# A value bias moved from TensorE's product of ones to GpSimd, and a running maximum taken every fourth step

## The chip, the core and the metric

The kernel runs on one core of a Trainium2 chip. The metric is device time in microseconds (us), the whole launch of one program. A core has TensorE (PE in the rows; its weight loads are PEld), VectorE (DVE), ScalarE (ACT), GpSimd (POOL) and SyncE (SP, which here only issues DMAs). The engines run their own instruction lists in order and meet only at semaphores.

## The reference, cut to what matters

The whole program is a two-layer block (attention over a long context, a mixture of experts, a scan, a second mixture). The change touches one stage only: the projection of the context to keys and values.

```python
kv = (cond @ Wkv + bkv).reshape(1, -1, 2, H, hd)   # cond: 24000 x 256, H = hd = 16
k, v = (kv[:, :, 0], kv[:, :, 1])
k = _fq_sym(k, axis=-1)      # scale per key and head: max|k| / 127, then round
v = _fq_sym(v, axis=2)       # scale per head and column, over all 24000 keys
```

So the values need, beside the bias, one maximum of |v| per column over all keys, before they can be rounded. The stage finds that maximum and stores the unrounded values to memory; the next stage rounds them.

## The kernel before, in words

The stage is `keys_and_values`. Its 24000 keys are cut into 192 tiles of 125 (`KT`), four tiles to a generation `n` (`GEN`, `NGEN` = 48). Each engine has a hand-written program, a Python loop that unrolls to a fixed list; nothing is scheduled by a planner. In a generation:

- **TensorE** projects four tiles. For each tile it first multiplies a 3-row matrix of ones by the bias split into three bf16 parts (line 438, once for the keys in `ps_k` and once for the values in `ps_v`), then adds the two halves of the product with the weights (line 440, f32). Between the tiles stand "pieces" (line 482: the first head's scores against the key rows, of generation n-4), and transposes of the key parts (line 457, of generation n-3). A piece waits for one of two score banks (`s_free`, line 481).
- **VectorE** handles a generation in two halves p = 0, 1. A half has three or four maxima over the pieces (line 528), the maximum of |k| per key and head (576), the maximum of |v| over the generation's four tiles for half of the columns (`value_top`, 545), the key scale (582), the rounding of the half before (514; after p = 1 of a generation it releases GpSimd through `kr_ready`), the reciprocal (588), the running maximum of the values (`value_max`, 551: `v_amax` = max of `v_amax` and `v_top`), and the scaled keys (592). `value_top` works one generation behind.
- **ScalarE** copies the values out of PSUM into `vb` (641), casts the key parts (687, 691) and copies the transposed rows (659).
- **GpSimd** splits the rounded keys into three parts: line 624, then 619 (of the generation before), then 629, then four small instructions (612 to 615) for the key scales.
- **SyncE** loads the context (402) and, after each second generation, stores the values `vb` (418) once `v_ready` is given.

`vb` has two buffers of two generations. Every twelfth generation has extra transposes of the scales (471).

Of the kernel before, what the change touches and what calls it, by code (L numbers as in the profile page):

```python
# [7 lines left out]
BATCH, SEQ, DIM = 16, 56, 256  # L8
# [4 lines left out]
P = 128  # L13
# [5 lines left out]
KT = 125  # L19
# [11 lines left out]
TBATCH = 48  # L31
NBATCH = NKEY // (KT * TBATCH)
# [25 lines left out]
def build(nc, t):  # L58
# [265 lines left out]
    def keys_and_values():  # L324
# [6 lines left out]
        bkv = sbuf(st, "bkv", [PARTS, 2 * DIM])  # L331
        bias_rest = sbuf(st, "bias_rest", [PARTS, 2 * DIM])
        bias_part = [sbuf(st, f"bias_part{i}", [PARTS, 2 * DIM], bf16) for i in range(PARTS)]
        bias = sbuf(st, "kv_bias", [PARTS, 2 * DIM], bf16)
        ones = sbuf(st, "kv_ones", [PARTS, KT], bf16)
# [8 lines left out]
        v_top = sbuf(st, "v_top", [KT, DIM])  # L344
# [11 lines left out]
        wkv_landed, bkv_landed, bias_ready = (semaphore(n) for n in ("wkv_landed", "bkv_landed", "kv_bias_ready"))  # L356
        cx_ld, cx_free = ([semaphore(f"{n}{u}") for u in range(3)] for n in ("cx_ld", "cx_free"))
        k_full, k_free, v_full, v_free = (semaphore(n) for n in ("k_full", "k_free", "v_full", "v_free"))
        v_ready, v_kept, v_out, v_seen = semaphore("v_ready"), semaphore("v_kept"), two("v_out"), semaphore("v_seen")
        scale_step, x_done, top_done = (semaphore(n) for n in ("scale_step", "x_done", "top_done"))  # L360
# [39 lines left out]
        def sp_program():  # L400
# [5 lines left out]
            sp.dma_start(bkv[:, :], bcast(t["L0_xattn_bkv"], PARTS)).then_inc(bkv_landed, 16)  # L406
# [16 lines left out]
        def pe_program():  # L423
            def project(n, p, piece):
# [77 lines left out]
        def dve_program():  # L502
# [33 lines left out]
            def columns(half):  # L536
                return v_top[:, half * P:(half + 1) * P], v_amax[:, half * P:(half + 1) * P]

            def value_top(n, half):

                if half == 0:
                    dve.wait_ge(v_kept, 1).then_inc(v_kept, -1)
                lo, heads = n % 2 * GEN, slice(half * HEADS // 2, (half + 1) * HEADS // 2)
                vg = vb[n // 2 % 2][:, heads, lo:lo + GEN, :].rearrange("p h t d -> p h d t")
                dve.tensor_reduce(columns(half)[0].rearrange("p (h d) -> p h d", d=HDIM), vg, axis=AX.X,
                                  op=ALU.max, apply_absolute_value=True).then_inc(top_done, 1)

            def value_max(n, half):
# [20 lines left out]
            for m in range(2 * NGEN):  # L569
# [19 lines left out]
                if n > 0:  # L589
                    value_max(n - 1, p)  # L590
# [1429 lines left out]
```

## Time and profile before

| | us |
|---|---|
| median of 3 runs | 5059.32 (5058.8 to 5062.23) |
| the profiled execution | 5057.85 |
| its span on the core | 5056.6 |
| the stage `keys_and_values` inside it | from about 68 to 792 |

The profile's rows count from the start of the span. The 1.25 us around the span belong to the launch. A matmul's row says when it began and when its last result is modelled to land, so rows of successive matmuls overlap: the step from one start to the next is what the engine is held for. In a timeline row the columns are start, duration, engine, line, operation, names and shapes, the count of merged instructions, and in brackets how long the engine was idle before and what ended that. A releaser such as "PEq L481" or "DVEq L527" is the wait that stands on that line of the engine's own program.

### The profile page before, as it was taken

The page shows a single profiled execution, that of the slowest core. Times are in us where ns is not written, and L with a number is a line of the kernel's source. Part 1 is how long each engine was busy: PE and PEld are TensorE (multiplying, and loading weights), DVE is VectorE, ACT ScalarE, POOL GpSimd, SP SyncE. Part 2 cuts the span into 40 slices and gives each one's busy share as a digit, 9 for nine tenths or more (in the row PEclk, how much of TensorE's full clock was granted, in tenths as well). Part 3 has the DMA queues.
Part 4 walks back from the last instruction along what each step waited for, and adds up shares of the span by engine and source line. Part 5 has one row for each costly group of instructions (what it writes and reads, how often), then busy time and mean ns, then how long its engine had stood idle before and what let it go on. Part 6 is the DMA issues. An engine that isn't in the chain of part 4 may idle for free. (4 is left out here: it accounts for less than half of the span.)

```text
span 5056.6 us, 167656 instructions
## 1 busy us (share of the span) xinstructions
PE 4802.4 (95%) x53945; PEld 2031.1 (40%) x53945; DVE 4131.4 (82%) x7118; ACT 3909.0 (77%) x6649; POOL 3559.4 (70%) x3867
## 2 busy tenths in 40 slices
PE   4999997999999999999999999999999999887979
PEld 3666652333333333333333333333333333324645
DVE  5888886989899898989898989989898989773242
ACT  1555445999999999999999999999999999881101
POOL 1555555888888888888888888888888888751000
PEclk8999997999999999999999999999999999998989
DMA  2545542111111111111111111111111111432000
GB/s 65 155 147 159 153 136 64 30 32 33 31 31 32 32 32 33 30 33 33 31 33 33 29 34 32 29 32 33 31 32 33 31 32 35 151 115 84 35 1 8
DMA packets 222834, 269.97 MB, mean 53 GB/s; under 512 B 34294, under 2 KB 202766, under 8 KB 221249
## 3 DMA queue, kind: packets, MB, share of 16 engines
q1 hardware_dynamic: 168641, 205.48, 14.7%
q10 hardware_dynamic: 53376, 53.76, 3.4%
q8 instruction: 492, 8.06, 0.7%
q14 instruction: 325, 2.66, 0.2%
HBM read 174.64 MB, written 82.97 MB: 51 GB/s over the span
## 5 line engine op out<-in xcount | busy, mean ns | idle before, releaser
L1295 ACT ACTIVATE e<-ps_sweep,sk 125x448 f32<-125x448 f32 x6144 | 3500.3, 632 | 225.0 <-ACTq L1294 121.2
L1328 DVE TENSOR_REDUCE unit_max<-ps_sweep 128x1 f32<-128x500 f32 x5040 | 3033.9, 670 | 266.9 <-DVEq L1327 255.0
L1557 POOL TENSOR_SCALAR r<-e 125x896 f32<-125x896 f32 x2976 | 2779.2, 949 | 589.2 <-POOLq L1556 525.1
L1026 PE MATMUL ps_sweep<-q,k 54*128 54x448 bf16 x5760 | 1864.3, 354 | 7.6 <-PEq L1016 1.4
L1081 PE MATMUL ps_av<-e,zt 126*17 126x224 f32 x24576 | 1709.2, 353 | 0.0
L1057 PE MATMUL ps_sweep<-k,q 48*128 48x500 bf16 x5040 | 1556.6, 378 | 25.1 <-PEq L1056 22.2
L1076 PE MATMUL ps_av<-r,vt 125*16 125x224 f16 x12288 | 852.2, 267 | 25.4 <-PEq L1067 13.5
L1057 PEld LDWEIGHTS ps_sweep<-k,q 48*128 48x128 bf16 x5040 | 316.6, 94 | 1068.2 <-issue 1062.7
L1026 PEld LDWEIGHTS ps_sweep<-q,k 54*128 54x128 bf16 x5760 | 530.4, 93 | 520.0 <-issue 409.8
L1081 PEld LDWEIGHTS ps_av<-e,zt 126*17 126x17 f32 x24576 | 627.6, 96 | 1.0 <-issue 0.5
L1076 PEld LDWEIGHTS ps_av<-r,vt 125*16 125x16 f16 x12288 | 299.8, 85 | 715.8 <-issue 715.6
L624 POOL TENSOR_TENSOR kq<-kparts,k_scale 125x1024 f32<-125x1024 bf16 x48 | 96.7, 2015 | 347.3 <-POOLq L618 244.2
L1748 ACT ACTIVATE gate<-ps_sweep 128x448 f32<-128x448 f32 (+1 forms) x74 | 40.2, 543 | 325.9 <-ACTq L1747 325.9
L528 DVE TENSOR_REDUCE unit_max<-ps_first 128x1 f32<-128x500 f32 x336 | 221.3, 672 | 74.9 <-DVEq L527 71.6
L1688 PE MATMUL ps_sweep<-hT,gu_w 128*128 128x448 f32 (+1 forms) x592 | 257.0, 558 | 3.5 <-PEq L1726 3.5
L440 PE MATMUL ps_k<-wkv,cx 128*125 128x256 f32 x768 | 252.4, 411 | 0.0
L1759 DVE TENSOR_TENSOR weighted<-ps_sweep,gate 128x448 f32<-128x448 f32 (+1 forms) x74 | 46.2, 624 | 242.1 <-DVEq L1758 242.1
L641 ACT ACTIVATE vb<-ps_v 125x512 f32<-125x512 f32 x96 | 57.2, 596 | 240.9 <-ACTq L639 240.9
L440 PE MATMUL ps_v<-wkv,cx 128*125 128x256 f32 x768 | 233.0, 386 | 0.0
L1573 POOL TENSOR_SCALAR vt<-vr 125x192 f16<-125x192 f32 x256 | 226.6, 885 | 0.5 <-POOLq L1571 0.3
L659 ACT ACTIVATE krows<-ps_krows 128x1000 bf16<-128x1000 bf16 x192 | 183.5, 1006 | 54.6 <-ACTq L658 54.5
L1565 POOL TENSOR_TENSOR vr<-vr,v_inv 125x192 f32<-125x192 f32 x256 | 155.4, 607 | 7.6 <-issue 7.3
(239 smaller groups left out, 2992.3 us busy)
## 6 DMA issues: line engine op xcount, KB each, us to landing
k_rows<-krows ACTq DMA_DIRECT2D x48, 1000.0 KB, 7.7
k<-k_rows SPq DMA_DIRECT2D x408, 93.8 KB
k<-k_rows SPq DMA_DIRECT2D x120, 281.2 KB
cx<-in_ctxT SPq DMA_DIRECT2D x48, 500.0 KB, 4.1
v_raw<-vb SPq DMA_DIRECT2D x24, 1000.0 KB
vr<-v_raw SPq DMA_DIRECT2D x128, 187.5 KB
cb<-in_ctxT SPq DMA_DIRECT2D x16, 1500.0 KB, 6.1
gu_w<-in_gu SPq DMA_DIRECT2D x5, 1536.0 KB, 11.0
```

What stands on the lines that cost most here:

```text
L440: last = [pe.matmul(ps[:, i, :], cx[u][:, c, tile], wkv[:, c, lo:lo + DIM], start=False, stop=(c == NC - 1)) for ps, lo in halves]
L528: top = dve.tensor_reduce(unit_max[:, b, n:n + 1], ps1[(n * NQB + b) % 2][:, 0:GK], axis=AX.X, op=ALU.max)
L659: copied = act.activation(rows[u][:, :, i * KT:(i + 1) * KT], pst[copied_turns.next()][:, :, 0:KT], ACT.Copy)
L1026: pe.matmul(score_bank(i, g, False)[:, 0:HALF], k2[u][:, i * KT:i * KT + P], q2[y][:, g * HALF:(g + 1) * HALF], start=True, stop=True, til ...
L1057: pe.matmul(ps[:, 0:SB], q1[y][rows, b * QB:(b + 1) * QB], k1[u][rows, at * SB:(at + 1) * SB], start=True, stop=True, tile_position=(ROWS1 ...
L1076: pe.matmul(psav[c:c + HDIM, lo:hi], vt[u][:, i + s, :], words[:, g, 2 * lo:2 * hi:2], start=False, stop=False, skip_group_check=True, til ...
L1081: last = pe.matmul(psav[c:c + WIDE, lo:hi], zt[u][0:ONES_ROW + 1, i + s, :], e[(i + s) % SLOTS][0:ONES_ROW + 1, g, lo:hi], start=False, st ...
L1295: act.activation(e[i % SLOTS][0:KT, g, :], score_bank(i, g, both)[0:KT, 0:HALF], ACT.Exp, scale=sk[u][:, i:i + 1]).then_inc(e_wrote, 1)
L1328: top = dve.tensor_reduce(unit_max[:, b, j * NPIECE + at:j * NPIECE + at + 1], ps[:, 0:SB], axis=AX.X, op=ALU.max)
L1557: pool.tensor_scalar(r[i % SLOTS][:, :, :], e[i % SLOTS][0:KT, :, :], 1.0, HALFWORD, ALU.mult, ALU.add)\
L1573: pool_done(pool.tensor_scalar(vt[u][:, tiles, :], vr[:, tiles, :], ROUND, ROUND, ALU.add, ALU.subtract))
L1688: last = pe.matmul(ps[0:n, 0:HALF], ffn.gu_w[:, x, at:at + n], hT[:, c, g * HALF:(g + 1) * HALF], start=(c == 0), stop=(c == NC - 1))
```

## The change

TensorE's product of ones now makes the bias of the keys only; the values' matmul starts with the weights. GpSimd gets a new instruction per generation, `add_bias(n)`: 125 x 1024 f32, `vb` = `vb` + the bias broadcast over the four tiles. It waits for ScalarE's copy (`v_kept`) and releases VectorE's `value_top` (`v_biased`); `v_ready`, the store's release, moves from ScalarE to GpSimd, behind the add of each odd generation. VectorE no longer updates `v_amax` in each half generation: `value_top` writes into one of four slots of `v_tops`, and each fourth generation a reduction over five slots (four new ones and the running one) makes the new running maximum. SyncE issues one more load at the start (the values' bias, broadcast to 125 partitions); the preparation of the key bias shrinks from 512 to 256 columns.

```diff
@@ pe project
-                        for ps, lo in halves:
-                            pe.matmul(ps[:, i, :], ones[:, :], bias[:, lo:lo + DIM], start=True, stop=False)
+                        pe.matmul(psk[m % 2][:, i, :], ones[:, :], bias[:, :], start=True, stop=False)
                         for c in range(NC):
-                            last = [pe.matmul(ps[:, i, :], cx[u][:, c, tile], wkv[:, c, lo:lo + DIM], start=False,
-                                              stop=(c == NC - 1)) for ps, lo in halves]
+                            last = [pe.matmul(ps[:, i, :], cx[u][:, c, tile], wkv[:, c, lo:lo + DIM],
+                                              start=(c == 0 and lo > 0), stop=(c == NC - 1)) for ps, lo in halves]
@@ dve value_top, value_max
-                    dve.wait_ge(v_kept, 1).then_inc(v_kept, -1)
+                    dve.wait_ge(v_biased, 1).then_inc(v_biased, -1)
...
+                top = v_tops[:, 1 + n % TOPS, half * P:(half + 1) * P].rearrange("p (h d) -> p h d", d=HDIM)
+                dve.tensor_reduce(top, vg, axis=AX.X, op=ALU.max, apply_absolute_value=True).then_inc(top_done, 1)
+
+            def value_seen(n, half):
                 dve.wait_ge(top_done, 1).then_inc(top_done, -1)
-                top, most = columns(half)
-                dve_done(dve.tensor_tensor(most, most, top, ALU.max))
+                if n % TOPS == TOPS - 1:
+                    cols = slice(half * P, (half + 1) * P)
+                    lo, to = ((0, TOPS + 1), (1, 0))[n // TOPS % 2]
+                    most = v_amax[:, cols] if n == NGEN - 1 else v_tops[:, to, cols]
+                    tops = v_tops[:, lo:lo + TOPS + 1, cols]
+                    dve_done(dve.tensor_reduce(most, tops.rearrange("p s c -> p c s"), axis=AX.X, op=ALU.max))
@@ pool
+            def add_bias(n):
+                pool.wait_ge(v_kept, 1).then_inc(v_kept, -1)
+                lo = n % 2 * GEN
+                x = vb[n // 2 % 2][:, :, lo:lo + GEN, :]
+                added = pool.tensor_tensor(
+                    x, x, bv[:, :].rearrange("p (h o d) -> p h o d", h=HEADS, o=1).to_broadcast([KT, HEADS, GEN, HDIM]),
+                    ALU.add)
+                if n % 2 == 0:
+                    added.then_inc(v_biased, 1)
+                else:
+                    pool_done(added)
+                    pool.sem_inc(v_biased, 1)
+                    pool.sem_inc(v_ready, 1)
...
+            pool.wait_ge(bv_landed, 16).then_inc(bv_landed, -16)
             for n in range(NGEN):
                 q4, r4 = by_head(kq[n % 2]), by_head(rest[n % 2])
+                add_bias(n)
                 pool.wait_ge(kr_ready, 1).then_inc(kr_ready, -1)
@@ act values_kept
-                    if n % 2 == 1:
-                        act.sem_inc(v_ready, 1)
```

On TensorE, one tile of a generation and the piece behind it; before:

```order
L438 MATMUL ps_k<-kv_bias,kv_ones 125x256
L438 MATMUL ps_v<-kv_bias,kv_ones 125x256
L440 MATMUL ps_k<-wkv,cx 125x256
L440 MATMUL ps_v<-wkv,cx 125x256
L440 MATMUL ps_k<-wkv,cx 125x256
L440 MATMUL ps_v<-wkv,cx 125x256
L482 MATMUL ps_first<-krows,q 128x500 [waits s_free]
```

The same tile in the changed kernel (lines 442 and 444 are the former 438 and 440, 486 the former 482):

```order
L442 MATMUL ps_k<-k_bias,k_ones 125x256
L444 MATMUL ps_k<-wkv,cx 125x256
L444 MATMUL ps_v<-wkv,cx 125x256
L444 MATMUL ps_k<-wkv,cx 125x256
L444 MATMUL ps_v<-wkv,cx 125x256
L486 MATMUL ps_first<-krows,q 128x500 [waits s_free]
```

One of six matmul rows of each tile is gone; the order of the others and the waits of the piece stay.

On GpSimd, the end of one generation's work and the start of the next, in the changed kernel (647, 640 and 652 are the former 624, 619 and 629; 619 to 622 the former 612 to 615):

```order
L619 CAST t_parts<-k_inv 125x4x16
L620 TENSOR_TENSOR t_rest<-k_inv,t_parts 125x64 [waits pool_wrote]
L621 CAST t_parts<-t_rest 125x4x16 [waits pool_wrote]
L622 TENSOR_TENSOR t_parts<-t_rest,t_parts 125x4x16 [waits pool_wrote]
L628 TENSOR_TENSOR vb<-vb,bv 125x16x64 [waits pool_wrote,v_kept]
L647 TENSOR_TENSOR kq<-kparts,k_scale 125x1024 [waits pool_wrote,kr_ready]
L640 TENSOR_TENSOR kparts<-krest,kparts 125x4x16x16 [waits mid_ready]
```

Line 628 is new; before, the multiplication (now 647) stood right behind the last small instruction.

On VectorE, p = 0 of a generation in which the five slots are reduced, in the changed kernel (583, 589, 518, 595 and 599 are the former 576, 582, 514, 588 and 592):

```order
L583 TENSOR_REDUCE k_amax<-ps_k 125x32 [waits k_full]
L547 TENSOR_REDUCE v_tops<-vb 125x128 [waits v_biased]
L589 TENSOR_SCALAR k_scale<-k_amax 125x2x16 [waits scale_step]
L518 TENSOR_SCALAR kparts<-k_scaled 125x2x256
L532 TENSOR_REDUCE unit_max<-ps_first 128x1 [waits s_full]
L595 RECIPROCAL k_inv<-k_scale 125x32 [waits scale_step]
L558 TENSOR_REDUCE v_tops<-v_tops 125x128 [waits top_done]
L599 TENSOR_TENSOR k_scaled<-ps_k,k_inv 125x512 [waits dve_wrote,scale_step]
```

Line 558 stands where line 551 stood, but in one generation of four only, and the wait of `value_top` is now on GpSimd's `v_biased`.

## Rows read from the trace of the kernel before

**Rows 1.** The page: busy time of each engine.

```profile
PE 4802.4 (95%) x53945; PEld 2031.1 (40%) x53945; DVE 4131.4 (82%) x7118; ACT 3909.0 (77%) x6649; POOL 3559.4 (70%) x3867
```

**Rows 2.** Steady and draining stretch: PE, PEld, DVE, ACT, POOL busy, PEclk, DMA, GB/s.

```profile
133.00:743.00 610.00, 595.40 (x3459) 388.10 (x3459) 510.72 (x906) 308.40 (x353) 346.24 (x302) 0.99 0.50 150
743.00:792.00 49.00, 31.69 (x168) 15.73 (x167) 29.12 (x46) 20.90 (x22) 16.21 (x15) 0.55 0.41 129
```

**Rows 3.** Timeline, TensorE, one tile and the piece behind it.

```profile
414.14 0.32 PE L438 MATMUL ps_k<-kv_bias,kv_ones 3*125 3x256 bf16 x1
414.30 0.27 PE L438 MATMUL ps_v<-kv_bias,kv_ones 3*125 3x256 bf16 x1
414.50 0.70 PE L440 MATMUL ps_k<-wkv,cx 128*125 128x256 f32 x2
...
416.68 0.37 PE L482 MATMUL ps_first<-krows,q 48*128 48x500 bf16 x1 [0.20 <-PEq L481]
```

**Rows 4.** Timeline, GpSimd and one ScalarE row, one generation.

```profile
412.84 2.02 POOL L624 TENSOR_TENSOR kq<-kparts,k_scale 125x1024 f32<-125x1024 bf16 x1 [5.21 <-POOLq L618]
...
414.81 2.18 POOL L619 TENSOR_TENSOR kparts<-krest,kparts 125x1024 bf16<-125x1024 f32 x1
...
416.95 2.13 POOL L629 TENSOR_TENSOR krest<-kq,kparts 125x1024 f32<-125x1024 f32 x1
...
417.72 1.91 ACT L659 ACTIVATE krows<-ps_krows 128x1000 bf16<-128x1000 bf16 x2 [0.51 <-ACTq L658]
...
420.88 0.50 POOL L615 TENSOR_TENSOR t_parts<-t_rest,t_parts 125x64 bf16<-125x64 f32 x1 [0.18 <-POOLq L99]
...
426.59 2.01 POOL L624 TENSOR_TENSOR kq<-kparts,k_scale 125x1024 f32<-125x1024 bf16 x1 [5.21 <-POOLq L618]
```

**Rows 5.** Timeline, VectorE, the same generation.

```profile
407.38 0.24 DVE L551 TENSOR_TENSOR v_amax<-v_amax,v_top 125x128 f32<-125x128 f32 x1
...
410.04 0.68 DVE L528 TENSOR_REDUCE unit_max<-ps_first 128x1 f32<-128x500 f32 x1 [0.88 <-DVEq L527]
...
411.24 1.00 DVE L545 TENSOR_REDUCE v_top<-vb 125x128 f32<-125x512 f32 x1
...
412.25 0.41 DVE L514 TENSOR_SCALAR kparts<-k_scaled 125x512 bf16<-125x512 f32 x1
...
413.43 1.57 DVE L551 TENSOR_TENSOR v_amax<-v_amax,v_top 125x128 f32<-125x128 f32 x1
```

**Rows 6.** Groups by line and form: count, busy us, mean ns.

```profile
L545 DVE TENSOR_REDUCE v_top<-vb 125x128 f32<-125x512 f32 x96 | 97.4, 1014 | 0.1
...
L551 DVE TENSOR_TENSOR v_amax<-v_amax,v_top 125x128 f32<-125x128 f32 x96 | 85.0, 885 | 0.4
...
L576 DVE TENSOR_REDUCE k_amax<-ps_k 125x32 f32<-125x512 f32 x96 | 65.4, 681 | 17.5 <-DVEq L575 17.5
```

**Rows 7.** Two VectorE lines of the stage: duration ns min/median/max.

```profile
L582 DVE TENSOR_SCALAR k_scale<-k_amax x96: 181/203/1747, 88.5 to 747.5; 125x32 f32<-125x32 f32 x96
L514 DVE TENSOR_SCALAR kparts<-k_scaled x96: 406/418/2406, 94.0 to 750.8; 125x512 bf16<-125x512 f32 x96
```

**Rows 8.** Timeline, GpSimd, first and fourth generation while the stage fills.

```profile
99.76 2.09 POOL L624 TENSOR_TENSOR kq<-kparts,k_scale 125x1024 f32<-125x1024 bf16 x1 [97.89 <-POOLq L623]
...
132.80 2.01 POOL L624 TENSOR_TENSOR kq<-kparts,k_scale 125x1024 f32<-125x1024 bf16 x1 [4.10 <-POOLq L618]
```

**Rows 9.** Timeline of the drain, after the last projection.

```profile
749.09 0.50 POOL L615 TENSOR_TENSOR t_parts<-t_rest,t_parts 125x64 bf16<-125x64 f32 x1 [0.18 <-POOLq L99]
...
751.12 1.00 DVE L545 TENSOR_REDUCE v_top<-vb 125x128 f32<-125x512 f32 x1
...
752.27 1.27 DVE L551 TENSOR_TENSOR v_amax<-v_amax,v_top 125x128 f32<-125x128 f32 x1
...
754.86 0.82 DVE L551 TENSOR_TENSOR v_amax<-v_amax,v_top 125x128 f32<-125x128 f32 x1
...
756.86 0.57 PE L482 MATMUL ps_first<-krows,q 48*128 48x500 bf16 x1 [6.24 <-PEq L481]
```

More of the change, by code:

```diff
@@ L31 @@
 TBATCH = 48
+TOPS = 4
 NBATCH = NKEY // (KT * TBATCH)
@@ L330, in keys_and_values @@
         wkv = sbuf(st, "wkv", [P, NC, 2 * DIM])
[L331 to L335, printed above, removed]
+        bk = sbuf(st, "bk", [PARTS, DIM])
+        bv = sbuf(st, "bv", [KT, DIM])
+        bias_rest = sbuf(st, "bias_rest", [PARTS, DIM])
+        bias_part = [sbuf(st, f"bias_part{i}", [PARTS, DIM], bf16) for i in range(PARTS)]
+        bias = sbuf(st, "k_bias", [PARTS, DIM], bf16)
+        ones = sbuf(st, "k_ones", [PARTS, KT], bf16)
         cx = [sbuf(st, f"cx{u}", [P, NC, GK]) for u in range(3)]
@@ L343, in keys_and_values @@
         rows = [sbuf(st, f"krows{u}", [P, NBLK, GK], bf16) for u in range(2)]
-        v_top = sbuf(st, "v_top", [KT, DIM])
+        v_tops = sbuf(st, "v_tops", [KT, TOPS + 2, DIM])
         q0 = sbuf(st, "q0", [HROWS, TOK], bf16)
@@ L355, in keys_and_values @@
         s_full, s_free, t_copied, t_out = (semaphore(n) for n in ("s_full", "s_free", "t_copied", "t_out"))
-        wkv_landed, bkv_landed, bias_ready = (semaphore(n) for n in ("wkv_landed", "bkv_landed", "kv_bias_ready"))
+        wkv_landed, bk_landed, bv_landed, bias_ready = (
+            semaphore(n) for n in ("wkv_landed", "bk_landed", "bv_landed", "k_bias_ready"))
         cx_ld, cx_free = ([semaphore(f"{n}{u}") for u in range(3)] for n in ("cx_ld", "cx_free"))
@@ L359, in keys_and_values @@
         v_ready, v_kept, v_out, v_seen = semaphore("v_ready"), semaphore("v_kept"), two("v_out"), semaphore("v_seen")
+        v_biased = semaphore("v_biased")
         scale_step, x_done, top_done = (semaphore(n) for n in ("scale_step", "x_done", "top_done"))
@@ L405, in sp_program @@
             load_ctx(0)
-            sp.dma_start(bkv[:, :], bcast(t["L0_xattn_bkv"], PARTS)).then_inc(bkv_landed, 16)
+            sp.dma_start(bk[:, :], bcast(t["L0_xattn_bkv"][0:DIM], PARTS)).then_inc(bk_landed, 16)
+            sp.dma_start(bv[:, :], bcast(t["L0_xattn_bkv"][DIM:2 * DIM], KT)).then_inc(bv_landed, 16)
             load_ctx(1)
@@ L534, in maximum @@
                     dve.sem_inc(rows_used, 1)
[L536 to L537 removed]
             def value_top(n, half):
                 if half == 0:
[L542 removed]
+                    dve.wait_ge(v_biased, 1).then_inc(v_biased, -1)
                 lo, heads = n % 2 * GEN, slice(half * HEADS // 2, (half + 1) * HEADS // 2)
                 vg = vb[n // 2 % 2][:, heads, lo:lo + GEN, :].rearrange("p h t d -> p h d t")
[L545 to L548 removed]
+                top = v_tops[:, 1 + n % TOPS, half * P:(half + 1) * P].rearrange("p (h d) -> p h d", d=HDIM)
+                dve.tensor_reduce(top, vg, axis=AX.X, op=ALU.max, apply_absolute_value=True).then_inc(top_done, 1)
+            def value_seen(n, half):
                 dve.wait_ge(top_done, 1).then_inc(top_done, -1)
[L550 to L551 removed]
+                if n % TOPS == TOPS - 1:
[4 more added lines that the diff above has]
+                    dve_done(dve.tensor_reduce(most, tops.rearrange("p s c -> p c s"), axis=AX.X, op=ALU.max))
                 if half == 1 and n % 2 == 1:
                     dve.sem_inc(v_seen, 1)
[L555 to L557 removed]
+            dve.wait_ge(bk_landed, 16).then_inc(bk_landed, -16)
+            dve_done(dve.tensor_copy(bias_part[0][:, :], bk[:, :]))
+            dve_done(dve.tensor_tensor(bias_rest[:, :], bk[:, :], bias_part[0][:, :], ALU.subtract))
             dve_done(dve.tensor_copy(bias_part[1][:, :], bias_rest[:, :]))
@@ L565, in dve_program @@
                                      ALU.mult, ALU.add).then_inc(bias_ready, 1)
-            dve_done(dve.memset(v_amax[:, :], 0.0))
+            dve_done(dve.memset(v_tops[:, 0, :], 0.0))
             dve.sem_inc(k_free, 2)
@@ L589, in dve_program @@
                 if n > 0:
-                    value_max(n - 1, p)
+                    value_seen(n - 1, p)
                 scale_wait()
@@ L598, in dve_program @@
                 value_top(NGEN - 1, half)
-                value_max(NGEN - 1, half)
+                value_seen(NGEN - 1, half)
             for n in range(NGEN - 4, NGEN):
```

3 lines of the change are left out of this document (removed).

## The prediction

> **What bounds the kernel now.** I began with the busy shares [rows 1]: TensorE is at 95% of the span, VectorE at 82%, GpSimd at 70%. These are means over stages with different limits, and the change touches only the projection stage, so I read its steady stretch by itself [rows 2]: 595 of 610 us TensorE, 511 VectorE, 346 GpSimd, at the full clock (granted 0.99 of 2.4 GHz). TensorE looks like the bound, but its busy time is modelled, so I checked it in the timeline. The stage repeats: GpSimd's line 624 starts at 412.84 and at 426.59 [rows 4], a period of 13.75 us, and from generation 3 to generation 46 there are 43 such intervals. In one period TensorE waits for another engine once: 0.20 us for a free score bank, before the piece at 416.68 [rows 3]. VectorE waits 0.88 us for a piece [rows 5], GpSimd 5.21 us for the rounded keys [rows 4]. So TensorE is the bound, VectorE is close behind it, and GpSimd has 5 us to spare.
>
> VectorE's own time hides a second thing. Line 551 takes 0.24 us at 407.38 but 1.57 us at 413.43 [rows 5]; the second ends at 415.00, just after GpSimd's line 624 ends (412.84 + 2.02 = 414.86) [rows 4]. It is held up by GpSimd. Over the stage line 551 costs 85 us, 885 ns each [rows 6].
>
> **TensorE loses a matmul per tile.** The two products of ones start 0.16 us apart, and the values' one is followed by the weights after 0.20 us [rows 3]. That step of 0.20 is a change from bf16 to f32 operands, which the keys' product will now meet instead, so the removed one is worth 0.16 us; 0.20 is the upper bound, and nothing if the step is really the loading of the next weights. I take 0.16: two equal products behind each other show it. Four tiles make 0.64 us per generation.
>
> **VectorE loses line 551.** The 0.20 us wait of TensorE stands behind the chain 551 (held up), 592, three maxima; without the hold-up of 1.33 us it goes. A plain generation of VectorE falls from 13.75 - 0.88 = 12.87 us to 12.87 - 0.24 - 1.57 = 11.06 us. TensorE's period becomes 13.75 - 0.64 - 0.20 = 12.91 us, so VectorE keeps up.
>
> Every fourth generation has two reductions of 640 elements to 128. The trace shows no such one; line 576 (512 contiguous elements) takes 0.68 us and line 545 (512 elements, read across the tiles) 1.01 us [rows 6], which scaled by 640/512 give 0.85 and 1.27 us. The new one reads across slots, as 545 reads across tiles, so it should be near the upper value. Such a generation takes VectorE 12.8 to 13.6 us, 0 to 0.7 us over the period; I charge 0.5 us in 11 of them, 5.5 us.
>
> **GpSimd gains the add.** Lines 624, 619 and 629 work on as many elements in 2.02, 2.18 and 2.13 us [rows 4]; I take 2.13. Where does it fall? GpSimd ends its generation at 420.88 + 0.50 = 421.38, and the values are copied before that (ScalarE's rows end at 419.63, and `v_kept` follows) [rows 4]. So the add lies in the idle 5.21 us and delays line 624 by nothing. But it is a new link: the next `value_top` waits for it, and line 514 behind `value_top` starts GpSimd's next round. That loop is: end of 514 at 412.66 [rows 5], GpSimd's round to 421.38, its own wait of 0.18, the add of 2.13, a hand-over of 0.18 (as 514 to 624), then from 545's start to 514's end 1.42 [rows 5]; sum 12.63 us. In odd generations GpSimd waits for its own add before it signals, 0.18 more: 12.81, so 12.72 in the mean. That is below 12.91, by 0.19 us only.
>
> The store of the values now waits for the add too, some 4 us later than `v_kept`. Behind it on SyncE's queue stands the next context load, which waits for a generation still to be worked on, and the buffer is reused three generations later: this costs nothing. ScalarE loses one semaphore.
>
> **A rule that speaks against it.** Where line 551 met line 624 it stood still until the other ended [rows 4, 5], and lines 582 and 514 show single cases of 1747 and 2406 ns against medians of 203 and 418 [rows 7]. The add puts 2.13 us more of GpSimd's work into each generation. But line 514 of p = 0 comes after `value_top`, which waits for the add, and p = 1's 582 and 514 lie before it, so in the steady generations nothing that can be held up lies beside the add. The Trainium skill (SBUF — State Buffer, section Who interferes with whom) says that VectorE and GpSimd share one pair of ports, that an instruction with two SBUF inputs or in a two-port mode makes the later one block fully, and that a tensor reduction never contends. The trace agrees for line 551, and by that rule the new reduction, unlike 551, would be free of it. The same skill (Perfetto Trace Analysis, Optimizing Scalar/DVE Operations) warns that moving work between these two might not help; that is the rival of contention below.
>
> **The edges of the stage.** While the stage fills, three generations take 132.80 - 99.76 = 33.0 us [rows 8], faster than the new loop: about 10.6 for the first, which has no line 619, and 12.9 for two, 36.4. I charge 3 us. In the drain GpSimd ends its small instructions at 749.59; the add, its wait and hand-over put `value_top` at 752.08 instead of 751.12, and two reductions of 1.27 replace 1.27 + 0.82 [rows 9]: 1.4 us, all on the path, since TensorE's piece at 756.86 waited 6.24 us for VectorE. At the start the bias chain is half as wide: 0 to 1.5 us, I take 1.
>
> **The sum.** 43 x (13.75 - 12.91) = 36.1; - 5.5 - 3 + 1 - 1.4 = 27.2 us saved. Against the profiled execution's own 5057.85 that is 5030.6; this execution is 1.5 us below the median of 5059.32, so I give 5032. A measurement of this kernel tells about 0.2%, 10 us, from no change.
>
> **The rivals.**
>
> *GpSimd's loop becomes the bound.* If the add is held up once by line 514 (0.41) it takes 2.54, and the loop 13.13 us. For it: the margin is only 0.19 us. Against: the round of 8.5 us hardly varies. Loss 0.22 x 43 = 9.5 us, so 18 saved: 5041.
>
> *Contention stays.* If each generation still has one hold-up of 1.33 us on VectorE, a plain generation takes 12.4 us, still below 12.91, but one with reductions 14.9: 2.0 x 11 = 22 instead of 5.5. About 11 saved: 5048.
>
> *The removed product was hidden.* If the 0.16 us is the loading of weights that must happen anyway, only the wait goes: 0.20 x 43 = 8.6, less 8.9 for the reductions and edges: 5059. For it: the ends of matmuls in the rows are modelled; against: two equal products start 0.16 apart [rows 3].
>
> *Slower: the add is slow.* Its operands are in an order that no GpSimd row has (heads outside, tiles inside, the bias repeated over the tiles, written in place). The loop is 10.59 us without the add, and 13.55 is where the 8.9 us of charges are paid (13.75 - 8.9/43): from 2.96 us on the kernel is slower. At 3.5 us the loop is 14.09: 0.34 x 43 + 8.9 = 23.5 us lost, 5083. Against: three different access orders all give 2.0 to 2.2.
>
> **Chances.** My forecast (18 to 44 us saved) 0.55; GpSimd's loop 0.15; contention 0.10; hidden 0.09; slower 0.11. Faster by over 10 us: the first two, and half of the third, 0.75; within: the rest of the third, the fourth, and a sliver of the last, 0.15; slower 0.10. The range reaches from the upper bound of the product (0.20 per tile: 1.00 x 43 = 43, and the 1 us at the start, 44 saved, with none of the charges) to contention's 11 us less 3: 5015 to 5051. The forecast's own is 5015 to 5041.
>
> **What would show it.** Right: line 624 of the changed trace returns after 12.8 to 13.1 us; TensorE's wait before the piece is gone; the add takes 2.0 to 2.3 us and ends before VectorE asks for it; the reductions take 0.85 to 1.3 us and none is held up. Wrong: VectorE idle before `value_top`, waiting for GpSimd; the add at 3 us or more; TensorE's tile no shorter than before; lines 582 or 514 held up in each generation.

## The result

| | before | changed |
|---|---|---|
| median, us | 5059.09 (8 runs, 5055.64 to 5063.34) | 5044.94 (8 runs, 5040.44 to 5051.19) |
| ratio, 95% interval | | 0.9974 (0.9963 to 0.9984) |
| the profiled execution, us | 5057.85 | 5051.19 |
| its span, us | 5056.6 | 5048.4 |

The changed kernel is 14 us faster (0.26%; 8 to 19 us by the interval). The direction is as forecast, but the gain is half of the 27 us forecast and less than the 18 us at which the forecast's own range ended; the time lies inside the whole range (5015 to 5051) only because that reached down to the contention rival, which did not set it. The profiled execution of the changed kernel is the slowest of its eight, so I take the stage apart and compare that, not the span.

The stage has five marks in every trace: SyncE's issue of the load of `wkv`; TensorE's first product of ones; the fourth start of GpSimd's multiplication (624, now 647); its 47th start, 43 intervals later; and GpSimd's first memset of the next stage (of `less`), which stands just behind the projection. All terms below are differences of such start times.

| us | start | fill | 43 intervals | drain | stage | span behind it |
|---|---|---|---|---|---|---|
| before | 11.62 | 53.11 | 608.27 | 53.33 | 726.33 | 4262.20 |
| changed | 12.89 | 58.65 | 584.25 | 55.46 | 711.25 | 4267.51 |
| difference | +1.3 | +5.5 | -24.0 | +2.1 | -15.1 | +5.3 |

The stage gives 15.1 us, which agrees with the timed 14 us. Of the 15.1, 3.5 us lie in three intervals with extra transposes, which vary from execution to execution of one kernel (below), so 11.6 us are left that the change explains. The part behind the stage has the same instructions in both kernels and varied between 4258.6 and 4269.6 us over all the profiles of this study, so its 5.3 us is no effect of the change.

The forecast was -36.1 + 5.5 = -30.6 in the 43 intervals, +3 in the fill, -1 at the start and +1.4 in the drain. Every one of the four came out worse. In the 43 intervals, 40 are plain or carry reductions; the other three, with extra transposes of the scales, are read apart below. The plain period fell from 13.75 to 13.02 us (forecast 12.91), and each fourth interval is longer. GpSimd's multiplications of the changed kernel in the timeline, an interval of 13.70 us with reductions and a plain one of 13.01:

```profile
357.83 2.01 POOL L647 TENSOR_TENSOR kq<-kparts,k_scale 125x1024 f32<-125x1024 bf16 x1 [1.95 <-POOLq L639]
371.53 2.01 POOL L647 TENSOR_TENSOR kq<-kparts,k_scale 125x1024 f32<-125x1024 bf16 x1 [2.59 <-POOLq L639]
384.54 2.01 POOL L647 TENSOR_TENSOR kq<-kparts,k_scale 125x1024 f32<-125x1024 bf16 x1 [1.90 <-POOLq L639]
```

The first window of [rows 2] in the changed kernel:

```profile
133.00:743.00 610.00, 588.25 (x3355) 386.33 (x3355) 496.81 (x864) 322.32 (x363) 461.36 (x358) 0.98 0.52 155
```

GpSimd went from 346 to 461 us in this window, which is the adds of 2.35 us (the stage's 48 take 112.7 us) and the faster period; VectorE is down from 511 to 497. The window is fixed in time and no longer ends with the last projection, so only shares are read from it: TensorE still holds 588 of 610 us and remains the bound.

**The tile on TensorE.** First two rows of before, for a tile whose piece waited for nothing (the tile of [rows 3] ends in a wait), then the same tile of the changed kernel:

```profile
407.23 0.32 PE L438 MATMUL ps_k<-kv_bias,kv_ones 3*125 3x256 bf16 x1
...
409.51 0.38 PE L482 MATMUL ps_first<-krows,q 48*128 48x500 bf16 x1
```

```profile
402.62 0.32 PE L442 MATMUL ps_k<-k_bias,k_ones 3*125 3x256 bf16 x1
402.87 0.70 PE L444 MATMUL ps_k<-wkv,cx 128*125 128x256 f32 x2
...
404.79 0.38 PE L486 MATMUL ps_first<-krows,q 48*128 48x500 bf16 x1
```

From its first product to its piece the tile took 409.51 - 407.23 = 2.28 us and now takes 404.79 - 402.62 = 2.17: the removed product was worth 0.11 us, not 0.16. The reason stands in the two rows in the middle: the step from the keys' product to the weights is now 0.25 us. Before, it was 0.16 to the values' product and 0.20 from there to the weights, 0.36 together [rows 3]. So 0.05 us of what stood between the two products is still spent when the second one is gone; on what, these rows don't tell. Beside it, the waiting tile of [rows 3] took 416.68 - 414.14 = 2.54 us, 0.26 more than 2.28: the wait cost 0.26 us, not the 0.20 in its brackets.

**TensorE's waits for a score bank** (the view of waits, 150 to 690 us: total, times, longest). Before, then the changed kernel:

```profile
PE ps_first L482 <- PEq L481: 7.6, 38, 0.4
```

```profile
PE ps_first L486 <- PEq L485: 4.2, 9, 0.8
```

The wait of every generation is gone, as forecast; what is left falls in the generations with reductions. The rows of one of these, on VectorE and TensorE (timeline):

```profile
358.42 1.16 DVE L558 TENSOR_REDUCE v_tops<-v_tops 125x128 f32<-125x640 f32 x1
...
366.02 1.17 DVE L558 TENSOR_REDUCE v_tops<-v_tops 125x128 f32<-125x640 f32 x1
367.55 0.69 DVE L599 TENSOR_TENSOR k_scaled<-ps_k,k_inv 125x512 f32<-125x512 f32 x1 [0.35 <-DVEq L511]
368.97 0.37 PE L486 MATMUL ps_first<-krows,q 48*128 48x500 bf16 x1 [0.43 <-PEq L485]
```

The second reduction, at 366.02 in p = 1, is followed by line 599 and then by the maxima that free a score bank; TensorE waits 0.43 us at 368.97. In a plain generation VectorE waits 1.21 us for a piece ahead of p = 1 and 0.57 us at its end:

```profile
401.43 0.68 DVE L532 TENSOR_REDUCE unit_max<-ps_first 128x1 f32<-128x500 f32 x1 [1.21 <-DVEq L531]
...
403.68 0.76 DVE L518 TENSOR_SCALAR kparts<-k_scaled 125x512 bf16<-125x512 f32 x1
...
407.81 0.68 DVE L532 TENSOR_REDUCE unit_max<-ps_first 128x1 f32<-128x500 f32 x1 [0.57 <-DVEq L531]
...
409.00 1.01 DVE L547 TENSOR_REDUCE v_tops<-vb 125x128 f32<-125x512 f32 x1
```

So a reduction of 1.17 us fits into the first of these gaps, and not into the second.

**The add** in the same plain generation on GpSimd:

```profile
406.30 2.35 POOL L628 TENSOR_TENSOR vb<-vb,bv 125x1024 f32<-125x1024 f32 x1 [0.27 <-POOLq L625]
410.61 2.01 POOL L647 TENSOR_TENSOR kq<-kparts,k_scale 125x1024 f32<-125x1024 bf16 x1 [1.97 <-POOLq L639]
```

It ends at 408.65 us, 0.35 us before VectorE's line 547 starts at 409.00. Over the whole stage (groups by line and form: count, busy us, mean ns, idle before) VectorE stood idle ahead of line 547 for 7.0 us only:

```profile
L628 POOL TENSOR_TENSOR vb<-vb,bv 125x1024 f32<-125x1024 f32 x48 | 112.7, 2349 | 111.7 <-POOLq L625 111.7
L547 DVE TENSOR_REDUCE v_tops<-vb 125x128 f32<-125x512 f32 x96 | 97.6, 1017 | 7.2 <-DVEq L543 7.0
L518 DVE TENSOR_SCALAR kparts<-k_scaled 125x512 bf16<-125x512 f32 x96 | 56.0, 584 | 0.2 <-DVEq L525 0.2
L558 DVE TENSOR_REDUCE v_tops<-v_tops 125x128 f32<-125x640 f32 x22 | 25.6, 1164 | 0.0
```

Nearly all of the 7.0 us, 2.97 + 3.77, falls in the fill, where VectorE waits for the add and TensorE behind it for 2.15 us; further on TensorE waits 3.54 us for its first piece (timeline):

```profile
111.17 1.01 DVE L547 TENSOR_REDUCE v_tops<-vb 125x128 f32<-125x512 f32 x1 [2.97 <-DVEq L543]
114.14 0.29 PE L442 MATMUL ps_k<-k_bias,k_ones 3*125 3x256 bf16 x1 [2.15 <-PEq L437]
124.30 1.02 DVE L547 TENSOR_REDUCE v_tops<-vb 125x128 f32<-125x512 f32 x1 [3.77 <-DVEq L543]
133.03 0.57 PE L486 MATMUL ps_first<-krows,q 48*128 48x500 bf16 x1 [3.54 <-PEq L485]
```

TensorE's clock falls there too. The window from 93 to 133 us (columns as in [rows 2]), before and in the changed kernel:

```profile
93.00:133.00 40.00, 37.85 (x201) 26.88 (x200) 30.57 (x54) 16.15 (x20) 23.07 (x21) 1.00 0.38 111
```

```profile
93.00:133.00 40.00, 32.62 (x154) 23.44 (x153) 24.36 (x41) 13.13 (x17) 28.37 (x21) 0.95 0.26 77
```

In the kernel before the granted clock is 1.00 from 89.1 us to the end of the fill. In the changed kernel it is 0.50 (1.2 GHz) from 115.5 to 119.0 us, behind the wait of 2.15 us, and from 132.6 to 139.4 us, at the end of the wait of 3.54; two products with the weights, 0.70 us before, take 1.22 there. So the longer fill is made of longer waits of TensorE, 7.4 us in all against 2.1, and of more time at the lower clock, 15.9 us against 9.4 (both fills start at 0.50, up to 88.2 and 89.1 us).

**The start.** SyncE's issue of the three query loads, behind the context loads, before and in the changed kernel, and the first product of the latter:

```profile
70.37 1.45 SPq L410 DMA_DIRECT2D q<-q_rows  x3
```

```profile
71.01 0.29 SPq L411 DMA_DIRECT2D bv<-in_L_xattn_bkv  x1
...
72.29 3.14 SPq L415 DMA_DIRECT2D q<-q_rows  x3
...
78.30 0.47 DVE L571 SCALAR_TENSOR_TENSOR k_bias<-bias_part,ident,k_bias 3x256 bf16<-3x256 bf16 x1
...
82.53 0.44 PE L442 MATMUL ps_k<-k_bias,k_ones 3*125 3x256 bf16 x1 [20.58 <-PEq L437]
```

With the broadcast load of the values' bias ahead of them, the three issues took 3.14 us instead of 1.45, and the first product came 1.3 us later after the load of `wkv` than before. The bias chain is done at 78.77 us and is not what TensorE waits for: the last query load, issued at 73.26, took 8.2 us to land (6.5 before), and the product starts 1.06 us behind that landing.

**The drain.** After the last add VectorE has both halves' maxima and reductions to do before it turns to the scores, and TensorE's piece waits 8.63 us (6.24 in [rows 9]):

```profile
734.49 2.34 POOL L628 TENSOR_TENSOR vb<-vb,bv 125x1024 f32<-125x1024 f32 x1 [0.27 <-POOLq L625]
737.10 1.01 DVE L547 TENSOR_REDUCE v_tops<-vb 125x128 f32<-125x512 f32 x1
738.27 1.25 DVE L558 TENSOR_REDUCE v_amax<-v_tops 125x128 f32<-125x640 f32 x1 [0.15 <-DVEq L552]
...
743.24 0.57 PE L486 MATMUL ps_first<-krows,q 48*128 48x500 bf16 x1 [8.63 <-PEq L485]
```

### The profile page after: what moved, and what is told of

It is laid out like the page before. It is cut to its first block and busy times, and to the rows that moved or that the text cites. A ratio compares the mean times of both kernels' runs of the same rounds, so it can differ in the third digit from the quotient of the medians.

```text
span 5048.4 us, 167274 instructions
## 1 busy us (share of the span) xinstructions
PE 4781.4 (95%) x53753; PEld 2024.0 (40%) x53753; DVE 4100.5 (81%) x7046; ACT 3919.3 (78%) x6649; POOL 3678.5 (73%) x3915
## 5 line engine op out<-in xcount | busy, mean ns | idle before, releaser
L1316 ACT ACTIVATE e<-ps_sweep,sk 125x448 f32<-125x448 f32 x6144 | 3505.2, 634 | 225.3 <-ACTq L1315 119.0
L628 POOL TENSOR_TENSOR vb<-vb,bv 125x1024 f32<-125x1024 f32 x48 | 112.7, 2349 | 111.7 <-POOLq L625 111.7
## 6 DMA issues: line engine op xcount, KB each, us to landing
gu_w<-in_gu SPq DMA_DIRECT2D x5, 1536.0 KB, 10.8
```

The costliest lines, as they stand in the source:

```text
L1316: act.activation(e[i % SLOTS][0:KT, g, :], score_bank(i, g, both)[0:KT, 0:HALF], ACT.Exp, scale=sk[u][:, i:i + 1]).then_inc(e_wrote, 1)
```

## The experiments

My theory after the result: TensorE's period without waits is the bound, the removed product is worth 0.11 us per tile, the second reduction costs in each fourth generation, and the add costs at the edges alone. The rivals: GpSimd's loop through the add, or the remaining contention, sets the new period. The runs have 5 to 12 timed executions each. The add alone, the fourth step alone, no value bias and maxima two generations behind ran on one chip with the kernel before (5058.17 us median there), the other timed three on another (5059.94).

| | start | fill | 43 intervals | drain | stage | ratio (95%) |
|---|---|---|---|---|---|---|
| the add alone | 12.81 | 58.96 | 600.52 | 54.83 | 727.12 | 1.0003 (0.9994 to 1.0011) |
| the fourth step alone | 11.57 | 53.33 | 607.07 | 53.33 | 725.30 | 0.9990 (0.9981 to 0.9999) |
| no value bias | 11.41 | 51.30 | 595.74 | 53.81 | 712.26 | 0.9998 (0.9989 to 1.0006) |
| the same again | 11.23 | 51.68 | 602.77 | 53.75 | 719.43 | one execution |
| maxima two generations behind | 13.05 | 54.09 | 586.79 | 57.72 | 711.65 | 0.9976 (0.9966 to 0.9986) |
| halves apart | 12.95 | 58.60 | 575.99 | 55.46 | 703.00 | 0.9955 (0.9942 to 0.9967) |
| all four mended | 11.32 | 54.14 | 579.86 | 50.53 | 695.85 | 0.9942 (0.9929 to 0.9954) |
| no add | 11.33 | 47.81 | 589.23 | 53.45 | 701.82 | 0.9953 (0.9939 to 0.9966) |

### The add alone

The changed kernel with the running maximum as before, in each step:

```diff
-                if n % TOPS == TOPS - 1:
-                    ...
-                    dve_done(dve.tensor_reduce(most, tops.rearrange("p s c -> p c s"), axis=AX.X, op=ALU.max))
+                top, most = columns(half)
+                dve_done(dve.tensor_tensor(most, most, top, ALU.max))
```

> Only the bias half of the change: GpSimd adds the values' bias, VectorE keeps the running maximum in each half generation. Theory (the removed product is worth 0.11 us per tile, the old hold-up of the running maximum behind GpSimd's first multiplication stays, the stage fills some 5 us more slowly): the steady period falls from 13.75 to about 13.3 us, 43 x 0.44 = 19 us, less 5.5 in the fill, 1.3 at the start and 1 to 2 in the drain, so 10 to 12 us saved, 5047 to 5049. Rival (the gain went to the port that VectorE and GpSimd share: the second running maximum of the generation now meets the add and stands still for up to 2.1 us too): the period is 13.75 or more, and the kernel is no faster than before, 5059 to 5080.

It ran at 5059.24 us against 5058.17: no change. The period is 13.52 us in every plain generation, of the kernel's multiplications:

```profile
349.87 2.01 POOL L643 TENSOR_TENSOR kq<-kparts,k_scale 125x1024 f32<-125x1024 bf16 x1 [2.36 <-POOLq L635]
363.40 2.01 POOL L643 TENSOR_TENSOR kq<-kparts,k_scale 125x1024 f32<-125x1024 bf16 x1 [2.37 <-POOLq L635]
```

VectorE's running maximum is held up as before, and TensorE's wait for the score bank has grown from 7.6 to 15.8 us:

```profile
363.98 1.57 DVE L554 TENSOR_TENSOR v_amax<-v_amax,v_top 125x128 f32<-125x128 f32 x1
```

```profile
PE ps_first L486 <- PEq L485: 15.8, 38, 0.7
```

So of the 0.44 us that TensorE's work is shorter only 0.23 arrive in the period, the rest goes into a longer wait for VectorE; and the 7.8 us that this gives over the 43 intervals are lost at the edges: the stage is 727.12 us against 726.33. A period near 13.3 would have needed that wait to stay as it was.

### The fourth step alone

The kernel before with the slots and the reduction of each fourth step; the bias stays on TensorE:

```diff
-                top, most = columns(half)
-                dve_done(dve.tensor_tensor(most, most, top, ALU.max))
+                if n % TOPS == TOPS - 1:
+                    ...
+                    dve_done(dve.tensor_reduce(most, tops.rearrange("p s c -> p c s"), axis=AX.X, op=ALU.max))
```

> Only the other half: the running maximum each fourth generation, the bias of the values still by TensorE. Theory (VectorE's hold-up stood ahead of the piece for which TensorE waited some 0.27 us, and two reductions in one generation overrun it): plain generations 13.5 us, those with the reductions 13.8 to 14.2, 33 x 0.27 less 11 x 0.3 = 5 to 7 us saved, 5052 to 5054. Rival (VectorE was a bound of its own, so that freeing 1.8 us per generation is worth much more): 13.2 us or less in the plain generations and 15 us or more saved.

It ran at 5054.3 us, 3.9 us faster (0.5 to 9.6 by the interval). The period is 13.4 to 13.5 us, and 13.71 with reductions:

```profile
344.78 2.01 POOL L628 TENSOR_TENSOR kq<-kparts,k_scale 125x1024 f32<-125x1024 bf16 x1 [5.01 <-POOLq L622]
358.28 2.01 POOL L628 TENSOR_TENSOR kq<-kparts,k_scale 125x1024 f32<-125x1024 bf16 x1 [5.02 <-POOLq L622]
371.99 2.01 POOL L628 TENSOR_TENSOR kq<-kparts,k_scale 125x1024 f32<-125x1024 bf16 x1 [5.22 <-POOLq L622]
```

```profile
PE ps_first L483 <- PEq L482: 0.7, 2, 0.4
```

The wait of TensorE is gone and the period is shorter by 0.25 us, the 0.26 read above. The 43 intervals are only 1.2 us shorter in this execution because the three with extra transposes took 65.3 us against 58.4; the other 40 are 8.1 us shorter. This is TensorE's own period with the values' product: 13.50 us, and the theory held here.

### No value bias

The kernel before without the values' product; the values' bias is left out of the computation:

```diff
-                        for ps, lo in halves:
-                            pe.matmul(ps[:, i, :], ones[:, :], bias[:, lo:lo + DIM], start=True, stop=False)
+                        pe.matmul(psk[m % 2][:, i, :], ones[:, :], bias[:, 0:DIM], start=True, stop=False)
```

> The kernel before without the values' product of ones and with nothing in its place: the values' bias is left out. It prices the removed product by itself. Theory (0.11 us per tile, as the matmuls' starts in the changed trace say): period 13.75 - 0.44 = 13.3 us, 48 x 0.44 = 21 us saved, 5038. Rival (0.16 us per tile, as forecast, and the rest lost elsewhere): period 13.1 us, 31 us saved, 5028. The fill, with no add, takes no longer than before: 52 to 53 us from TensorE's first product to the fourth of GpSimd's first multiplications, where the changed kernel took 58.7.

The period is 13.52 us and TensorE's wait 15.5 us, both as with the add alone:

```profile
PE ps_first L481 <- PEq L480: 15.5, 38, 0.4
```

Two kernels with and without the add, both with the held-up running maximum, have the same period, so it is not set by the add. It is no loop of VectorE alone either, as in each period VectorE waits for a piece and TensorE for a score bank (timeline):

```profile
362.61 0.68 DVE L527 TENSOR_REDUCE unit_max<-ps_first 128x1 f32<-128x500 f32 x1 [0.57 <-DVEq L526]
...
369.24 0.37 PE L481 MATMUL ps_first<-krows,q 48*128 48x500 bf16 x1 [0.41 <-PEq L480]
```

The loop runs through both: from the piece at 355.72 TensorE works through two tiles without a wait, VectorE waits for the piece behind them, then works, hold-up included, until it frees a score bank for the piece at 369.24. In the kernel before it is the same, with 13.75 us, VectorE's 0.88 [rows 5] and TensorE's 0.20 [rows 3]; two of the four tiles lie on this loop, and 13.75 - 2 x 0.11 = 13.53. Neither theory had that number. The time, 5058.86 us, is no gain, though the stage of this execution is 14 us shorter. Its twelve runs lie in two groups, 5048.76 to 5052.53 and 5056.95 to 5066.19, and the run's mean granted clock goes with them (0.972 to 0.974, and 0.969 to 0.972).

### The same kernel again

> The kernel before without the values' product of ones a second time (the values' bias is left out), for another profiled execution. Its times fell into two groups, near 5050 and near 5062. Theory (TensorE's clock falls to its lower level for a time that differs from one execution to the next in each of the three generations with extra transposes): period 13.52 us again, and those three intervals 17.3, 18.8 or about 21.8 us each, longer in an execution of the slower group. Rival (the groups differ in the period or in the following stage): those three intervals as in the first profile.

This execution took 5061.21 us, the first one 5050.07. The plain periods are the same 13.52 us. What differs is an interval with extra transposes: 17.29, 18.80 and 18.74 us in the first execution, 21.52, 21.74 and 18.69 in the second, 7.1 us together. A window of 4 us in the first of them (PE, PEld, DVE, ACT, POOL busy, PEclk, DMA, GB/s), in the first execution and in the second:

```profile
280.00:284.00 4.00, 4.00 (x29) 2.54 (x28) 2.53 (x5) 2.32 (x3) 0.00 (x0) 1.00 0.99 353
```

```profile
280.00:284.00 4.00, 4.00 (x10) 2.27 (x9) 0.68 (x1) 0.00 (x0) 0.00 (x0) 0.50 0.98 336
```

The granted clock stays at 1.00 (2.4 GHz) in the one and is 0.50 (1.2 GHz) in the other. The spans differ by 10.7 us; 7.2 of that lie in the stage and 3.3 behind it. So executions of one kernel differ by such falls of the clock; what puts a run into one group or the other was not settled.

### Maxima two generations behind

The changed kernel, with `value_top` and `value_seen` one generation later, so that VectorE asks for an add long after it has ended:

```diff
-                if n > 0:
-                    value_top(n - 1, p)
+                if n > 1:
+                    value_top(n - 2, p)
...
-                if n > 0:
-                    value_seen(n - 1, p)
+                if n > 1:
+                    value_seen(n - 2, p)
```

> The changed kernel, but VectorE takes the values' maximum two generations behind, not one, so that the add has a generation more before it is waited for; the drain then has two generations' maxima to take. Theory (the loop through the add bounds the stage only while it fills): VectorE's waits of 3.0 and 3.8 us in the fill go, and the fill from TensorE's first product to the fourth first multiplication falls from 58.7 to 53 or 54 us; the steady period stays at 13.0 us and 13.7 in each fourth generation; the drain grows by about 2 us; in all 2 to 4 us faster than the changed kernel. Rival (the loop costs in each generation too): the steady period falls to 12.9 or less, and each fourth generation below 13.5.

The loop through the add is loosened by a generation, and the periods stay at 13.06 and 13.70 us, so GpSimd's loop is not the bound in the steady generations. The 40 intervals without extra transposes take 529.3 us, as in the changed kernel. The fill falls from 58.65 to 54.09 us: VectorE no longer waits for the add there, and the clock stands at 0.50 for 6.8 us instead of 10.2 behind 93 us. The drain grows from 55.46 to 57.72, with two generations of maxima left at the end. At 5046.32 us it can't be told from the changed kernel, so the 2 to 4 us expected in all are not shown.

### Halves apart

The changed kernel with the two reductions taken out of `value_seen` and put at p = 0 of two following generations:

```diff
+                if p == 0 and n >= TOPS and n % TOPS < 2:
+                    reduce_tops(n // TOPS - 1, n % TOPS)
```

> The changed kernel, but the two reductions over the slots no longer fall into one generation: one half of the columns is reduced in p = 0 of one generation, the other half in p = 0 of the next, where VectorE waited 1.2 us for a piece anyway. Theory (the fourth generation is 0.7 us longer because its second reduction, at p = 1, stands where VectorE has only 0.5 us of slack): every generation takes 13.0 to 13.2 us, the steady stretch falls from 584.3 to 577 to 579 us, 5 to 7 us saved against the changed kernel. Rival (the reductions cost by their number, not by their place): the steady stretch stays within 2 us of 584.

```profile
353.58 2.01 POOL L651 TENSOR_TENSOR kq<-kparts,k_scale 125x1024 f32<-125x1024 bf16 x1 [1.96 <-POOLq L643]
366.69 2.02 POOL L651 TENSOR_TENSOR kq<-kparts,k_scale 125x1024 f32<-125x1024 bf16 x1 [2.01 <-POOLq L643]
379.79 2.01 POOL L651 TENSOR_TENSOR kq<-kparts,k_scale 125x1024 f32<-125x1024 bf16 x1 [1.98 <-POOLq L643]
```

```profile
PE ps_first L486 <- PEq L485: 0.3, 1, 0.3
```

Nearly every interval is now 13.05 to 13.12 us, those with a reduction among them, and TensorE's wait is gone: a reduction costs some 0.05 us where VectorE has 1.2 us to spare, and the second one cost 0.7 us where it has 0.57. The 43 intervals are 8.3 us shorter than in the changed kernel, but 3.2 of that lie in the three with extra transposes (51.7 us against 55.0); the place of the reductions gives the other 5.0. The kernel runs at 5036.55 us.

### No add

The changed kernel without the add and its load; the values' bias is left out of the computation:

```diff
-                add_bias(n)
...
-                    dve.wait_ge(v_biased, 1).then_inc(v_biased, -1)
+                    dve.wait_ge(v_kept, 1).then_inc(v_kept, -1)
```

> The changed kernel without the add and its load: the values' bias is left out, the running maximum each fourth generation stays. It prices the add by itself. Theory (the add costs nothing while the stage is steady, and 5.5 us in the fill, 1.3 at the start, 2 in the drain): steady stretch 584 us as with the add, start 11.5, fill 52 to 53, drain 53.5, 8 to 10 us faster than the changed kernel, 5035 to 5037. Rival (the add also costs in each generation, through the loop or the port): steady stretch 575 us or less.

It ran at 5036.28 us. The plain period is 12.95 to 13.06 us, as with the add (13.00 to 13.07), and 13.70 with reductions: in the steady generations the add costs nothing. The fill is 47.81 us against 58.65, so 10.8 us of the changed kernel's fill are the add's; I had expected less there. TensorE's first piece waits 1.06 us here instead of 3.54, and the clock stays at 1.00 from 82.9 us to the end of the fill, so the falls of the clock are part of the add's price in the fill. In the add alone and halves apart, where VectorE also asks for the add of the generation before, the clock is at 0.50 for the same 10.2 us and the fill takes 58.96 and 58.60 us. With 1.6 at the start and 2.0 in the drain the add costs 14.4 us at the edges. The 43 intervals came out longer (589.23) only by the three with extra transposes, 60.6 us here against 55.0 in the changed kernel's execution.

### All four mended

Halves apart, maxima two generations behind, the load of the bias behind the query loads, and in the drain the scores' maxima taken between those of the values:

```diff
-            sp.dma_start(bv[:, :], bcast(t["L0_xattn_bkv"][DIM:2 * DIM], KT)).then_inc(bv_landed, 16)
             load_ctx(1)
             load_ctx(2)
             for i in range(PARTS):
                 sp.dma_start(q0[i * HDIM:(i + 1) * HDIM, :], q_rows[0:HDIM, :]).then_inc(q0_landed, 16)
+            sp.dma_start(bv[:, :], bcast(t["L0_xattn_bkv"][DIM:2 * DIM], KT)).then_inc(bv_landed, 16)
...
-            for n in range(NGEN - 4, NGEN):
+            for i, n in enumerate(range(NGEN - 4, NGEN)):
...
+                for half in ((0, 1), (0,), (1,), ())[i]:
+                    value_top(NGEN - 2 + (i > 0), half)
+                    value_seen(NGEN - 2 + (i > 0), half)
```

> The changed kernel with four things mended at once: the values' maximum two generations behind, the reductions apart as in the run beside it, the last maxima of the values taken between the maxima of the drain instead of ahead of them, and the load of the values' bias behind the loads of the first head's queries. Theory: start 11.5 to 12 us, fill 54, steady 577 to 580, drain 50 to 52 (the piece of the drain no longer waits 8.6 us for VectorE), stage about 695 to 698 us against 711, so about 14 us faster than the changed kernel, 5030 to 5033. Rival (the drain is bound by ScalarE's copies and TensorE's transposes, and what VectorE gives up is waited for elsewhere): drain 55, stage 700 to 703.

```profile
70.66 1.44 SPq L414 DMA_DIRECT2D q<-q_rows  x3
72.15 0.44 SPq L415 DMA_DIRECT2D bv<-in_L_xattn_bkv  x1
...
726.06 0.57 PE L486 MATMUL ps_first<-krows,q 48*128 48x500 bf16 x1 [3.30 <-PEq L485]
```

The query loads are issued in 1.44 us again, the start is 11.32 us, the piece of the drain waits 3.30 us instead of 8.63, and the drain takes 50.53 us. At 5030.03 us it is the fastest version of all, 30 us faster than the kernel before and 15 faster than the changed one by their medians. The stage alone accounts for it: 726.33 - 695.85 = 30.5 us. The 43 intervals are 579.86 us rather than the 575.99 of halves apart because of the intervals with extra transposes, 56.4 against 51.7.

## Why the prediction was right in direction and too large

**The step that failed first: the removed product at 0.16 us per tile.** "Two equal products behind each other show it" was the reason, and the assumption behind it was that the keys' product would meet the switch to f32 operands at the same 0.20 us. It met it at 0.25, so the product was worth 0.11. In the period: forecast 0.64 + 0.20 = 0.84 us; measured 4 x 0.11 + 0.26 = 0.70, so 13.05, where most periods of halves apart begin (13.05 to 13.12); in the changed kernel the plain intervals average 13.02. Over 40 intervals (13.02 - 12.91) x 40 = 4.5 us of the gain. Two kernels without the add show the same size: 13.06 us with the product gone, 13.50 with it in place (the fourth step alone), 0.44 apart, which is 0.11 per tile.

**The reductions: right duration, charge too small.** 1.16 us lies in the forecast 0.85 to 1.27. The charge of 0.5 us was chosen between bounds (0 to 0.7) worked out from a whole generation's slack; the slack is split over two halves, and the second half has too little. The eleven intervals with reductions average 0.77 us over the plain ones, 8.5 us where 5.5 were charged. The halves apart show the place: with both reductions in the first half the 40 intervals are 5.0 us shorter.

**The edges: all three too small.** The fill cost 5.5 us (3 forecast): I had priced GpSimd's loop there, at 36.4 us for three generations, and they took 40.98 (100.20 to 141.18). VectorE was behind the loop, waiting 2.97 and 3.77 us for the add, and the waits of TensorE that followed came with 6.5 us more at the lower clock; I had put both at nothing. The start cost 1.3 us instead of giving 1: I had put the path on the bias chain, but in the changed kernel the last query load lands 2.7 us after that chain is done, and the load of the values' bias, which stands ahead of it in SyncE's queue, was not charged. The drain cost 2.1 us (1.4 forecast).

The account of the missing 12.1 us (27.2 forecast, 15.1 in the stage): 4.5 plain intervals + 3.0 reductions + 2.5 fill + 2.3 start + 0.7 drain - 1.0 for the three intervals with extra transposes, which gave 3.5 us instead of 2.5, is 12.0.

**What held.** TensorE is the bound, and its wait ahead of the piece stood behind line 551's hold-up: without line 551 the wait is gone (the fourth step alone). The add is hidden in GpSimd's idle time and ends 0.35 us before VectorE asks for it (0.19 forecast for the loop's margin), though it took 2.35 us, not 2.13. The store and the context load behind it cost nothing: in the steady stretch TensorE waits for score banks and transposed rows alone. The reduction is not held up by GpSimd: 1149 to 1182 ns in 22 cases, the one at 366.02 partly beside the add (366.59 to 368.94). The Trainium skill (SBUF — State Buffer, Who interferes with whom) says that a tensor reduction never contends for the shared ports, and the trace agrees.

**What I had not seen: the wait stands on a loop through both engines.** I treated TensorE's wait as a term beside the product. With the hold-up in place the period is that of the loop through two of TensorE's tiles and VectorE's held-up half: 13.75 us, and 13.52 with two products fewer on it. Without the hold-up it is TensorE's own list, 13.50 us with the product (the fourth step alone). Only when both are shortened does the period fall to 13.0. Either half of the change alone takes 0.23 to 0.25 us off the period, less than half of what the two take together, 0.73; the add alone even loses its part at the edges.

**The rivals.** GpSimd's loop as the bound fell with the maxima two generations behind, where the periods stayed. Contention stays in part: line 518 takes 584 ns on average (439 before) and 0.76 us at 403.68, in p = 1 of a plain generation, where it lies beside GpSimd's small instructions. One of its two instructions in a generation is so held up, 38 of 79 between 150 and 690 us, which the prediction had named as a sign of being wrong; but the 0.34 us, not 1.33, reach nobody, since with the halves apart TensorE has no wait left. The product that was hidden fell by the 0.11 us. A slow add was not met: 2.35 us lies below the 2.96 us from which it would have decided.

**Still open.** Why the timed runs without the value bias gained nothing although both of its traces have a shorter stage (by 14 and 7 us) is not explained by the stage. Behind it these two executions are 4.0 and 7.3 us longer than the profiled one of the kernel before, the second the longest of the study, but the granted clock is 0.98 there in all three, so the traces do not show the clock as the reason.

## What to carry to other kernels

Price a removed matmul from the step to what remains (predecessor to successor), not from the step between two equal ones. A charge for extra work on the second engine goes by the slack at its own place in the loop: the same reduction cost 0.7 us in one half and some 0.05 in the other. And a hand-over added to a steady loop is paid at the edges even when the loop hides it: 14.4 us here. Moving one load and one generation of lag gave back 1.6 at the start and 4.5 of the 10.8 in the fill, and the order of the drain more than its 2.0.

## What the runs showed of the hardware

- A second product of ones (bf16, 256 columns) behind the first adds 0.11 us to the tile at the full granted clock, though the two start 0.16 us apart; the step from a single one to the f32 weights is 0.25 us, from the second one 0.20.
- GpSimd's add in place with a repeated operand took 2.35 us for 125x1024 f32, against 2.01 to 2.18 for the three other instructions on as many elements in the steady stretch.
- The granted clock fell to 0.50 in the intervals with extra transposes for a time that differs from execution to execution: in two executions of one kernel (no value bias) such an interval took 17.3 us where the clock stayed up, and up to 21.7 where it fell. It also fell twice in the changed kernel's fill, for 10.2 us in all, around waits of TensorE of 2.15 and 3.54 us; in the kernel before, whose longest wait there is 1.32 us, it did not fall after 89.1 us.
- Three query loads behind one more broadcast load of 125 partitions were issued in 3.14 us instead of 1.45 (2.4 to 3.1 in all four kernels with that load ahead, 1.4 to 1.5 in the others), and in 1.44 again when that load stood behind them.
